# Cross attention: the mask added by VectorE, values folded in 64-row tiles, scores of two tiles together

### What is the reference?

```python
xn = layernorm(layernorm(x))                 # two norms, the second with gamma and beta
q = xn @ Wq                                  # (2, 512, 16 heads * 64)
k, v = split(context @ Wkv)                  # (2, 154, 16 * 64) each
dots = einsum("bhnd,bhmd->bhnm", q, k) * 64 ** -0.5
dots = where(mask, dots, -inf)               # mask (512, 154), the same for all heads
attn = softmax(dots)
x = x + einsum("bhnm,bhmd->bhnd", attn, v).reshape(2, 512, 1024) @ Wo + bo
x = x + ffn0(layernorm(x))
x = x + cross_attention(layernorm(x), context)   # 8 heads, no mask
x = layernorm(x); x = x + self_attention(layernorm(x)); x = x + moe(layernorm(x))
```

### What does the change do?

The mask is kept as f32 and added on VectorE: one instruction for each head adds it to the scores in PSUM, writes the negated sum to `prob` in SBUF and takes the smallest of it as the bias; the exponential then works in place in `prob`. Each head has 160 columns in `prob` (154 and 6 zeros), and the rest chunk has 128 rows, not 104. Folded values come from `VT` (two heads of 64 rows in one tile) in nine pieces of 64 rows of contraction instead of six of 128 rows with zeros. From step 2 on, scores of two tiles are computed next to each other in every even step, in both cross attentions. The double norm takes one power, r2 = ((var + eps) * eps + var) ** -0.5. Keys and queries of the later groups, columns of the bias rows and the statistics of the second batch move into the first steps; the loads of Wk and Wq are halved and the mask load comes earlier; a few matmuls whose results nobody reads are added at the start. In the self attention the once-normalised rows (`y`) are written after the twice-normalised ones.

```diff
+        CHUNK = (0, P, 3 * P, 4 * P)
+        PIECES = ((0, 0, 0, 0, slice(0, 128)), (1, 1, 1, 0, slice(32, 160)),
+                  (0, 0, 1, 0, slice(128, 160)), (1, 0, 0, 0, slice(64, 160)),
+                  (0, 1, 1, 32, slice(0, 32)), (1, 1, 0, 96, slice(0, 32)),
+                  (0, 1, 1, 64, slice(32, 96)), (1, 0, 2, 64, slice(0, 64)),
+                  (0, 1, 2, 0, slice(96, 160)))
+
...
-                for k, parts_ in enumerate((((0, 0),), ((0, P),), ((0, 2 * P), (1, PAIR + GAP - CUT)),
-                                            ((1, PAIR + GAP + P - CUT),), ((1, PAIR + GAP + 2 * P - CUT),))):
-                    for i, (j, at_) in enumerate(parts_):
-                        last = mm(ps[:, k * D:(k + 1) * D], vt_all[:, base + at_:base + at_ + P],
-                                  a.Wo[:, 2 * g + j, :], start=(i == 0), stop=(i == len(parts_) - 1))
+                for i, j, k, o, keys in PIECES:
+                    r, c = slice(DH * i, DH * (i + 1)), 2 * g + j
+                    last = mm(ps[o:o + keys.stop - keys.start, 512 * i + D * k:512 * i + D * (k + 1)],
+                              VT[r, c, b, keys], a.Wo[r, c, :], start=True, stop=True, skip_group_check=True)
                 last.then_inc(full(("vo", n, b, g)), 1)
...
-                if n == 0:
-                    for k, eye in enumerate((identb, identx)):
-                        for i in range(2):
-                            r = slice(DH * i, DH * (i + 1))
-                            last = mm(ps[:, 512 * i:512 * i + 2 * T].rearrange("p (j k) -> p j k", j=2),
-                                      eye[r, :], maskb[r, k, q, :].unsqueeze(1).broadcast_to([DH, 2, T]),
-                                      start=False, stop=(k == 1), skip_group_check=True)
+                                  a.KT[r, c, b, :], start=True, stop=True, skip_group_check=True)
...
             def step(a, t):
-                if t + 2 < len(a.tiles):
-                    scores(a, t + 2)
+                ahead = (t + 2,) if t < 2 else (t + 2, t + 3) if t % 2 == 0 else ()
+                for k in ahead:
+                    if k < len(a.tiles):
+                        scores(a, k)
                 turn(a, t)
                 if t:
                     values(a, t - 1)
...
-                context_rows(a, "v", range(0, 4), "K")
+                context_rows(a, "v", range(0, 2), "K")
+                context_rows(a, "k", range(4, 6), "K")
                 for c in range(4, 6):
                     query(a, 0, c, "K")
                 folded_values(a, 0, 0)
                 for t in range(len(a.tiles)):
-                    if t == 1:
+                    step(a, t)
+                    if t == 0:
+                        context_rows(a, "v", range(2, 4), "W")
+                        context_rows(a, "k", range(6, 8), "W")
                         for c in range(6, 8):
-                            query(a, 0, c)
-                    if t in (1, 2, 3):
-                        folded_values(a, 0, t)
-                    step(a, t)
+                            query(a, 0, c, "W")
+                    if t in (0, 1, 2):
+                        folded_values(a, 0, t + 1)
                     if t in (0, 1):
-                        context_rows(a, "v", range(4 + 2 * t, 6 + 2 * t), "T")
-                    if t == 5:
+                        context_rows(a, "v", range(4 + 2 * t, 6 + 2 * t), "W")
...
+            warm("S", 5)
             context()
-            context_rows(xa[0], "k", range(xa[0].C2), "K")
-            columns()
+            warm("S", 3)
+            context_rows(xa[0], "k", range(0, 2), "K")
+            first_columns()
+            warm("S", 3)
             xt(0, 0, "K")
+            context_rows(xa[0], "k", range(2, 4), "K")
             cross0()
...
             def exponentials(a, t):
                 n, k = a.n, a.t0 + t
-                ps = filled(act, ("s", n, t))
-                if k >= PSLOTS:
+                if n == 0:
+                    taken(act, ("s", n, t))
+                else:
+                    ps = filled(act, ("s", n, t))
                     a_, t_ = tiles[k - PSLOTS]
                     filled(act, ("pr", a_.n, t_ // a_.G))
-                act.wait_ge(nm_ready, k + 1)
+                    act.wait_ge(nm_ready, t + 1)
                 for j in range(G4):
-                    c, m = 512 * (j % 2) + T * (j // 2), 2 * (j % 2) + j // 2
-                    last = A.activation(prob[:, k % PSLOTS, j * T:(j + 1) * T], ps[:, c:c + T], ACT.Exp,
-                                        bias=nm[:, k % 4, m:m + 1], accum_out=z[:, k % 4, j:j + 1])
-                last.then_inc(freed(("s", n, t)), 1)
+                    p = prob[:, k % PSLOTS, j * TP:j * TP + T]
+                    if n == 0:
+                        last = A.activation(p, p, ACT.Exp, bias=nm[:, k % 4, j:j + 1], scale=-1.0,
+                                            accum_out=z[:, k % 4, j:j + 1])
+                    else:
+                        c = 512 * (j // 2) + T * (j % 2)
+                        last = A.activation(p, ps[:, c:c + T], ACT.Exp, bias=nm[:, k % 4, j:j + 1],
+                                            accum_out=z[:, k % 4, j:j + 1])
+                last.then_inc(e_ready if n == 0 else freed(("s", n, t)), 1)
...
                 dve.wait_ge(rstd_ready, B * stage + b + 1)
-                r = r2 if stage == 0 else rstd
+                r = r2 if stage in (0, 3) else rstd
                 for q in range(QT):
-                    dst = y if stage == 3 else xh
-                    ins = V.tensor_scalar(dst[:, b, q, :], src[:, b, q, :], mv[:, b, q, 0:1], r[:, b, q:q + 1],
+                    ins = V.tensor_scalar(xh[:, b, q, :], src[:, b, q, :], mv[:, b, q, 0:1], r[:, b, q:q + 1],
                                           ALU.subtract, ALU.mult)
-                if stage == 3:
-                    seq(ins)
-                    ins = tt(xh[:, b, :, :], y[:, b, :, :],
-                             r2[:, b, :].unsqueeze(2).broadcast_to([P, QT, D]), ALU.mult)
                 ins.then_inc(xh_ready, 1)
+
+            def carried(b):
+
+                dve.wait_ge(carry_ready, b + 1)
+                for q in range(QT):
+                    ins = V.tensor_scalar(y[:, b, q, :], x[:, b, q, :], mv[:, b, q, 0:1], rstd[:, b, q:q + 1],
+                                          ALU.subtract, ALU.mult)
+                ins.then_inc(y_ready, 1)
...
+            def masked(a, t):
+
+                b, q, g = a.tiles[t]
+                ps = filled(dve, ("s", 0, t))
+                if t >= PSLOTS:
+                    filled(dve, ("pr", 0, (t - PSLOTS) // a.G))
+                if t == 0:
+                    dve.wait_ge(mask_ready, 1)
+                for j in range(G4):
+                    c = 512 * (j // 2) + T * (j % 2)
+                    last = V.tensor_tensor_reduce(prob[:, t % PSLOTS, j * TP:j * TP + T], ps[:, c:c + T], maskb[:, q, :],
+                                                  -1.0, LARGEST, ALU.add, ALU.min, nm[:, t % 4, j:j + 1])
+                last.then_inc(freed(("s", 0, t)), 1)
+
             def maxima(a, t):
...
-                normalise(0, 1)
                 for t in range(len(a.tiles)):
+                    if t + 2 < len(a.tiles):
+                        maxima(a, t + 2)
+                    if t == 0:
+                        context_rows(a, "v", (3,))
+                        context_rows(a, "k", (7,))
+                    if t + 1 < len(a.tiles):
+                        divide(a, t + 1)
+                    if t == 0:
+                        query(a, 0, 7)
+                    if t and t % a.G == 0:
+                        row_sum(a, t // a.G - 1)
+                    if t % a.G == a.G - 1:
...
             statistics(0, 0)
-            context_rows(xa[0], "k", (1, 3))
-            dve.wait_ge(W["mask"], 48)
-            V.tensor_scalar(maskb[:, :, :, :].rearrange("p i q k -> p (i q k)"),
-                            masku[:, :, :, :].rearrange("p i q k -> p (i q k)"), -BLOCKED, BLOCKED, ALU.mult, ALU.add)\
-                .then_inc(mask_ready, 1)
+            dve.wait_ge(W["mask"], 16)
+            V.tensor_scalar(maskb[:, :, :].rearrange("p q k -> p (q k)"), masku[:, :, :].rearrange("p q k -> p (q k)"),
+                            -BLOCKED, BLOCKED, ALU.mult, ALU.add).then_inc(mask_ready, 1)
+            context_rows(xa[0], "k", (1,))
             normalise(0, 0)
-            context_rows(xa[0], "k", (5, 7))
-            statistics(0, 1)
-            dve.wait_ge(mask_ready, 1)
-            seq(V.tensor_reduce(allow[:, :, 0], maskb[:, 0, :, :], AX.X, ALU.max))
-            V.tensor_scalar(allow[:, :, 1], allow[:, :, 0], -BLOCKED, 0.0, ALU.mult, ALU.mult).then_inc(allow_ready, 1)
+            context_rows(xa[0], "k", (3,))
             cross0()
...
-                twice = stage in (0, 3)
-                seq(G.tensor_scalar(ve[:, b, :], mv[:, b, :, 1], EPS, None, ALU.add))
```

(48 more changed lines are left out.)

206 lines of the change are left out of this document (110 added, 96 removed).

### Where does the old version spend its time?

The page is one execution under the profiler, slowest core; times in us unless marked ns, Lnnn a source line. Parts: engine busy times, 40 slices in busy tenths (PEclk is TensorE's granted clock), DMA queues, the critical chain, the costliest instruction groups (busy, mean ns, idle before and its releaser), DMA issues. The chain is left out here.

```text
span 428.3 us, 7067 instructions
## 1 busy us (share of the span) xinstructions
PE 386.3 (90%) x2613; PEld 236.5 (55%) x2613; DVE 269.8 (63%) x574; ACT 229.7 (54%) x667; POOL 61.1 (14%) x102
## 2 busy tenths in 40 slices
PE   4788999999999999997879978998999989989996
PEld 2455887878888765675557857432222233324444
DVE  1664666656767276635487757487788879761253
ACT  1254686566767526210476847015777776776320
POOL 8617000001100110002083200200000002000020
PEclk9998999999999999997899989997999999999999
DMA  8920000000000000000000007307500000000000
GB/s 185 301 49 2 2 2 0 2 2 1 2 2 2 0 2 0 2 0 2 1 2 0 2 2 224 70 2 203 94 1 2 2 2 0 2 1 2 24 1 26
DMA packets 14946, 13.07 MB, mean 31 GB/s; under 512 B 3425, under 2 KB 13888, under 8 KB 14528
## 3 DMA queue, kind: packets, MB, share of 16 engines
q1 hardware_dynamic: 14206, 11.19, 10.4%
q10 hardware_dynamic: 705, 1.43, 1.2%
HBM read 8.88 MB, written 3.67 MB: 29 GB/s over the span
## 5 line engine op out<-in xcount | busy, mean ns | idle before, releaser
L1313 DVE TENSOR_REDUCE mx<-pS 128x2 f32<-128x1024 f32 x64 | 75.6, 1218 | 17.0 <-PE pS L693 16.6
L860 ACT ACTIVATE prob<-pS,nm 128x154 f32<-128x154 f32 x192 | 72.4, 395 | 10.0 <-DVE nm L1112 10.0
L1007 ACT ACTIVATE R<-pT 128x512 f32<-128x512 f32 x85 | 48.0, 607 | 12.0 <-PE pT L755 11.8
L1112 DVE TENSOR_REDUCE nm<-pS 128x4 f32<-128x616 f32 x48 | 38.2, 796 | 25.6 <-PE pS L397 21.7
L428 PE MATMUL pC<-space,turned 128*128 128x128 f32 x384 | 51.6, 278 | 0.0
L869 ACT COPY turned<-pT 128x512 f32<-128x512 f32 x48 | 28.2, 587 | 39.6 <-PE pT L407 39.6
L428 PEld LDWEIGHTS pC<-space,turned 128*128 128x128 f32 x384 | 47.6, 195 | 0.5 <-issue 0.5
L391 PE MATMUL pS<-space,R 64*128 64x154 f32 x384 | 37.9, 316 | 3.1 <-ACT R L832 1.2
L860 ACT ACTIVATION_READ_ACCUMULATOR prob<-pS,nm 128x1 f32 x192 | 40.4, 210 | 0.0
L1120 DVE TENSOR_TENSOR prob<-prob,rz 128x616 f32<-128x616 f32 x48 | 39.3, 819 | 1.6
L407 PE MATMUL pT<-ident,prob 128*128 128x128 f32 x192 | 31.6, 288 | 7.6 <-DVE prob L1120 7.5
(11 more groups left out here) (203 smaller groups left out, 591.4 us busy)
## 6 DMA issues: line engine op xcount, KB each, us to landing
space<-parts_scratch SPq DMA_DIRECT2D x8, 384.0 KB, 6.8
parts_scratch<-space SPq DMA_DIRECT2D x6, 256.0 KB, 2.2
parts_scratch<-space SPq DMA_DIRECT2D x2, 384.0 KB, 2.6
parts_scratch<-space SPq DMA_DIRECT2D x6, 128.0 KB, 2.1
x<-in_x_dram SPq DMA_DIRECT2D x2, 256.0 KB, 5.1
space<-in_L_xattn_Wq_dram ACTq DMA_DIRECT2D x1, 512.0 KB, 6.9
space<-in_L_xattn_Wo_dram SPq DMA_DIRECT2D x1, 512.0 KB, 4.9
upw<-in_L_ffn_up_w_dram SPq DMA_DIRECT2D x1, 512.0 KB, 5.6
```

The costliest lines, as they stand in the source:

```text
L860: last = A.activation(prob[:, k % PSLOTS, j * T:(j + 1) * T], ps[:, c:c + T], ACT.Exp, bias=nm[:, k % 4, m:m + 1], accum_out=z[:, k % 4, j ...
L1007: A.activation(PT[:, 4 * kt + j, :], ps[:, :], ACT.Exp, scale=SSCALE)\
L1112: V.tensor_reduce(nm[:, k % 4, :], ps[:, :].rearrange("p (i k) -> p i k", i=2)[:, :, 0:2 * T].rearrange("p i (j k) -> p i j k", j=2), AX.X ...
L1313: V.tensor_reduce(mx[:, u % 2, k // 2, j:j + 2], ps[:, :].rearrange("p (i k) -> p i k", i=2), AX.X, ALU.max).then_inc(freed(("ss", u, k)), 1)
```

### How long did it take before?

| | before |
|---|---|
| median time | 427.49 us |
| span of the profiled execution | 428.3 us |
| TensorE (PE) busy | 386.3 us (90%) |
| VectorE (DVE) busy | 269.8 us (63%) |
| ScalarE (ACT) busy | 229.7 us (54%) |
| GpSimd (POOL) busy | 61.1 us (14%) |
| first scores begin | 19.46 us |
| stretch from 41 to 140 us: PE, DVE busy | 98.56 us, 66.92 us of 99.00 |

### Did it help?

The kernel now needs 2.5% more time.

| | before | after |
|---|---|---|
| median time, first comparison | 428.45 us (4 runs, 425.01 to 446.24) | 440.41 us (4 runs, 435.95 to 444.35) |
| median time, second comparison, both kernels unchanged | 440.07 us (27 runs, 425.36 to 451.06) | 440.07 us (6 runs, 423.54 to 446.94) |
| span of the profiled execution | 428.3 us | 439.9 us |
| mean granted clock of TensorE in it | 0.975 | 0.944 |
| first scores begin | 19.46 us | 17.52 us |

The ratio of the first comparison is 1.0254, with a 95% interval of 1.0136 to 1.0373: slower, where 408 us was forecast.

A forecast was written before the change was run, and what follows sets the result against it. The prediction took TensorE to bound the first cross attention, its matmul queue having no gap in steady steps. Its sum was 427.5 - 9.5 (loop) - 3 (folding) - 7 (start) - 1 (second cross attention) = 407; it predicted 408 us, range 398 to 422.

The forecast's parts named there:

- Masks off TensorE: First cross attention: removing mask matmuls saves 0.36 us times 32 tiles, 11.5 us; 2 us given back for waits, net 9.5 us.
- VectorE 0.35 us a tile busier: First cross attention: four additions with a minimum (1.15 us) replace one 0.80 us reduction; 10 us over 29 tiles, 19.3 us idle.
- The forecast's way to the slower side: First cross attention: masked additions take 0.5 us unoverlapped, VectorE 38 us more over 32 tiles; about 438 us; slower by over 2%: 0.06.
- Folding in 64-row pieces: Folding of a group, 1.50 us: pieces able to run side by side save about 0.3 us in each of 12 groups, 3 us.
- Start, 5 us and 2 us: Scores of tile 0 (19.46 us) begin 5 us earlier; 2 us back from four query matmuls taking 3.68 us behind copies.
- The second cross attention: Second cross attention, without masks: gains about 1 us from its order and the earlier normalised rows.

### Why was the prediction wrong?

The forecast was 408 us, from a sum of 9.5 us gained in the steps of the first cross attention, 3 us by folding, 7 us at the start and 1 us in the second cross attention. Measured were 440.41 us against 428.45 us.

**The main cause: TensorE's granted clock, not the work.** The sum put the clock at nothing. In the profiled execution the first cross attention ended 3.6 us earlier (1.9 us by its earlier start, most of the rest since the kernel before had a clock of 0.83 from 30 to 40 us). The loss arose in the self attention, whose matmuls the diff does not touch: there the clock fell to 0.66 of full from 350 to 360 us and to 0.52, 0.50 and 0.79 from 380 to 410 us, each time behind a wait of TensorE for VectorE (1.70 and 1.41 us) that is as long in the kernel before (1.71 and 1.43 us). That stretch took 114.6 us, not 101.5. The same program run again took 423.5 to 446.9 us with mean clocks of 0.995 down to 0.931, and the unchanged kernel before beside it 425.4 to 451.1 us; both medians were 440.07 us. With those two waits filled with matmuls that nobody reads, the kernel after took 424.55 us; with matmuls added elsewhere, ahead of the second cross attention, it stayed at 443.99 us. So the 12 us between the two first medians are a draw of the clock in few runs, and the luckier draw was that of the kernel before: three of its first four executions took 430 us or less, and 11 of the 56 that followed. The sum had no term for the clock and its range no room. The times on record before gave a hint: the three runs went from 425.01 to 446.24 us. The Trainium skill, "TensorE: Matmul & The Clock Gate", Part 1, says that "the default state is throttled, and activity releases the throttle"; the traces agree, eight matmuls taking 1.06 us at full clock and 1.86 us behind a wait. That the same wait of 1.70 us lets the clock fall in one execution and not in another these runs show; what decides it they don't.

**What the change does with the clock nearly held.** With the five longest waits filled in both kernels, the time is 427.41 us before and 425.01 us after: a gain of 2.4 us where the sum had 20.5. Runs with the same mean clock differ by about 1 us, so part of the 2.4 us is clock too. In the first cross attention, for which the sum had its largest term, 125.33 us before and 125.40 us after pass from the first scores to the last values: what the masks give, the folding and the pairs take. The parts:

- *Masks off TensorE, 0.36 us a tile less 2 us for waits, 9.5 us.* The direction was right, the size was not: a step became 0.2 us shorter, and the mask alone gained 5.9 us (421.56 us against 427.41 us; about 7 us in runs with the same clock). The 0.36 us between the masks and the turn held a cost that stays: matmuls of 64 rows followed by ones of 128 rows take about 0.1 us more than among their own kind. Scores to turn is 0.72 us, scores to the 64-row masks was 0.62 us. The Trainium skill, "TensorEngine Tiling (Array Packing)", Key Properties, says that changing the tiling mode drains the engine; the 0.1 us fits that, though the traces don't show the drain itself.
- *VectorE 0.35 us a tile busier, inside its idle time.* Right: the four instructions take 0.96 us where the maxima took 0.72 us up to the next instruction, and a kernel without any mask was only 0.6 us shorter in that stretch. The forecast's way to the slower side, 0.5 us for each masked addition, did not happen (0.24 us from one to the next), though the time came out slower.
- *Folding in 64-row pieces, 3 us gained.* The step that was wrong in sign: a group takes 1.92 us, not 1.50, and the four groups of the second cross attention 7.48 us, not 5.52. That is 8 * 0.42 + 1.96 = 5.3 us lost. (The forecast's own 0.3 us in each of 12 groups is 3.6 us.) It took for granted that the pieces run side by side. They do, but only among pieces with the same number of weight columns: from one width to the next 0.20 us pass, where pairs of 128 columns follow each other in 0.105 us. The order of the nine pieces makes five such groups, 0.38 us each, and a kernel with two groups more in a fold took 2.65 us for it, 0.38 us each again, whether a group held one, two or three short pieces.
- *Start, 5 us and 2 us.* The first scores came 2 to 5 us earlier (14.9 to 17.5 us against 19.1 to 20.0 us), from one execution to the next, and the turn of tile 4 came 2.0 us earlier with the five waits filled (48.81 against 50.78 us), four longer foldings (1.7 us more) and the masks of the first tiles (1 us less) in between. No run has the earlier start alone: with half of the keys later but the loads left where they were, the first scores came 1.7 us later.
- *The second cross attention, about 1 us gained by its order and the earlier normalised rows.* The order, scores in pairs, was wrong in sign. With the scores of one tile in every step the filled kernel took 422.64 us instead of 425.01 us, and from first scores to last values 123.63 us instead of 125.40 us in the first cross attention and 59.92 us instead of 62.10 us in the second. With two buffers of scores the second of a pair stands in TensorE's program until the other engines free one (two waits of 1.05 us for ScalarE in the second cross attention), and turns that could go wait behind it. A pair saves only the change of row size between its two tiles: 1.25 us for both, against 0.72 us for each. With single scores the stage is 1.0 us shorter than the 60.96 us of a kernel that has of the change only the mask; which edit gave that isn't shown, nor what the earlier normalised rows gave.

By the two filled profiles and these stages, the earlier start gives 3.1 us; the steps and folds of the first cross attention nothing; the four folds of the second take 2.0 us and its steps 1.1 us (62.10 against 60.96 us). That is a gain of about nothing, near the 1 us that runs with the same clock differ by. How the first cross attention comes to nothing is only partly told: masks 0.2 us a tile, 6.6 us in 32 tiles (the kernel with the mask alone took 120.48 us for the stage, 4.9 us less, with a clock of 0.91 from 20 to 40 us in it), against 3.4 us for eight folds and 1.8 us for pairs leave 1.4 us, which the keys and queries moved behind the first scores and the wider rest chunk could hold; no run has them alone.

### What carries over to other kernels?

Before forecasting a few per cent, look at the spread of the times and at the granted clock beside them: where one program takes 425 or 446 us, first hold the clock by filling the waits of TensorE, and compare runs with the same mean clock. Here the filling is worth more than the change (440.07 to 427.41 us for the kernel before), and of the change only the mask on VectorE is shown to pay; the earlier start seems to. A matmul that is removed gives back its place in the queue, less the change of tile size that its neighbour now has to make. Smaller pieces are counted in changes of width, neither in matmuls nor in keys: sorted by width the nine pieces would make four groups instead of five, an estimate of 0.38 us less in each of 12 folds that nobody ran.

### What did the runs show of the hardware?

- Waits of TensorE of 1.4 to 1.7 us came ahead of a fall of its clock to half for 20 us and more in some executions and not in others of the same program: 0.50 to 0.52 from 380 to 400 us in one, 1.00 in another. With these waits filled the clock stayed at 1.00 there. The spread that this makes was 423.5 to 446.9 us.
- f32 matmuls of 64 rows in the two halves of the rows start 0.007 us apart, and with 128 weight columns took 0.056 us each side by side. Pieces of 32 or 64 columns run side by side in twos and threes as well; a change from one number of columns to the next took 0.20 us from start to start. A fold took 0.38 us for each group of equal width, with five groups (1.92 us) as with seven (2.65 us).
- f32 scores of 64 rows take 0.72 us up to a matmul of 128 rows and 0.62 us up to one of 64 rows.
- An f32 addition of PSUM and SBUF with a running minimum, 128x154, written to SBUF, repeats every 0.24 us on VectorE, the reading of the minimum (82 ns) included, while each instruction shows 313 ns.
